# Shared feed-forward passes issued inside the attention's last steps, in one block of engine programs

## The chip, the cores and the metric

One core of one Trainium2 chip. The time is the device time of the whole kernel in microseconds, one launch; the median of several runs is given. Five engines work side by side, each through its own list of instructions in order: PE (TensorE, matrix products), DVE (VectorE), ACT (ScalarE), Pool (GpSimd) and SP (SyncE, which issues most of the DMAs). They wait for one another by semaphores.

## What is computed

A post-norm layer on x of 32 sequences x 256 tokens x 128 channels: differential attention with 16 heads of 8, then a mixture of experts (8 experts, the best 2 of each token) with a shared expert beside them, hidden size 512.

```python
x = layernorm(x + attn(x))       # two softmaxes per head, att1 - lam * att2, head norm, c_w
logits = x @ gate_w + gate_b
top_w, top_i = top_k(logits, 2);  gw = softmax(top_w)
out = sum over e of combine[:, e] * (gelu(x @ w1[e] + b1[e]) @ w2[e] + b2[e])
shared = gelu(x @ ws1 + bs1) @ ws2 + bs2
x = layernorm(x + out + shared)
```

## The kernel before

**Attention** (L238 on) is one block of programs, one per engine. It is a software pipeline over `B + 4` = 36 steps of 12 slots (`for i in range(B + 4): for s in range(SLOTS)`); in step i sequence i has its maxima taken, sequence i-1 its exponentials and its products with the values, i-2 its heads combined and normed, i-3 its output projection and residual, i-4 its layer norm, its gate logits and the store of its rows (x1) to DRAM. Each engine's list holds, in slot order, what it does for each of these. In the last three steps (33, 34, 35) only the tail of the last sequences is left: turn_x1 (L1092), gate (L1100), transpose_heads (L1070), project_out (L1082) on PE, variance (L828), residual (L835) and save_logits (L854) on DVE, heads_rstd (L526 on) and residual_rstd (L557 on) on Pool, normalize (L655) on ACT.

**Routes.** 8 tiles of 128 tokens (4 sequences) make a route; there are 8. `choose` (six parts, L150 to L170, on DVE) finds the best two experts, `exp_gap` (L136, ACT) and `share_out` (L184) their weights, `rank` (L175, L178, PE) counts, `place_records` and `name_slots` (L194 to L205, DVE) give each record a slot, and `scatter` (L130, Pool, 16 indirect DMAs) writes the records to `xs_dram`, sorted by expert. Routes 0 to 6 lie in the attention's steps; route 7 (`LAST`) is done in the feed-forward's block.

**Feed-forward** (L1197 on) is a second block. The block of the attention ends for all engines together before it starts. It has `PASSES` = 55 passes over 512 tokens: 16 shared ones and `NB` = 39 blocks of one expert each. `SH` = 6 shared passes stand ahead of the blocks, ten behind them. A pass q has four chunks k (chunk number c = 4q + k):
- PE: `turn_x(q+1)` (L1623, transposes) at k = 0, `turn_out(q-1)` (L1653) at k = 1, then `up(c+2)` and `down(c)`, three products each (L1614 to L1616)
- ACT: the gelu h (L1464), its rounded part h_hi (L1467), at k = 0 x_hi (L1438)
- DVE: h_lo (L1585), at k = 1 x_lo (L1485), at k = 0 save_y (yt, L1539), at k = 2 save_rows (L1550 for a block, L1553 for a shared pass)
- Pool: for a block, four indirect DMAs of its rows to `y_dram` (L1404)

Before the first chunk DVE does the six parts of `choose(LAST)`, in chunk 0 share_out, place and slots, and in chunk 2 `plan_blocks` (L1499 to L1529), which computes in `table` the expert and the first row of each block. On `table_done` SP issues eight stores of a blank tile behind each expert's last record (L1323), the weights of the first four blocks (L1307, 1 MB each), waits for the stores and for all scatters, and issues the rows of the first blocks (L1300).

Behind the blocks, from the fourth pass on (`LATE` = 3), each pass carries two of the 16 result groups in its chunks k = 1 and k = 3: SP loads both expert outputs (L1344), Pool adds them (y_both L1416, res L1420), DVE takes the statistics (L1560, L1564, L1567), Pool the reciprocal root (rstd, L1429), DVE the shift (L1572), ACT writes the normed rows (L1446), SP stores them (L1354). What is left of the groups behind the last pass follows without passes.

Of the kernel before, what the change touches and what calls it, by code (L numbers as in the profile page):

```python
# [8 lines left out]
H, HS = 16, 8  # L9
# [198 lines left out]
def build(nc, x, q1_w, q2_w, k1_w, k2_w, v_w, c_w, lambda_q1, lambda_k1, lambda_q2, lambda_k2,  # L208
          gate_w, gate_b, w1, b1, w2, b2, ws1, bs1, ws2, bs2, out):
    ctx = ExitStack()  # L210
    with ctx:
# [17 lines left out]
        with ExitStack() as own:  # L229
            attention(nc, lambda n, s, d=F32: own.enter_context(nc.sbuf_tensor(n, s, d)), sem, pairs, ident, bias,  # L230
                      route, t)
        feed_forward(nc, sb, sem, banks, ident, bias, route, t)


def attention(nc, sb, sem, banks, ident, bias, route, t):
# [19 lines left out]
    w_raw = sb("w_raw", [P, 4, C])  # L255
    w_hi = sb("w_hi", [P, 4, C], F32R)
    w_lo = sb("w_lo", [P, 4, C], F32R)
    vw = sb("vw", [P, H, DV])
    vw_sum = sb("vw_sum", [P, H])
    vw_hi = sb("vw_hi", [P, H * DV], F32R)  # L260
    vw_lo = sb("vw_lo", [P, H * DV], F32R)
    cw = sb("cw", [P, 2, C])
    lam_in = sb("lam_in", [P, 4, H * HS])
    lam_prod = sb("lam_prod", [P, 2, H * HS])
    lam_sum = sb("lam_sum", [P, 2, H])
# [3 lines left out]
    x_in = [sb(f"x_in{i}", [P, NQT, C]) for i in range(2)]  # L269
    x_res = sb("x_res", [P, NQT, C])  # L270
    xT_hi = sb("xT_hi", [P, T], F32R)
    xT_lo = sb("xT_lo", [P, T], F32R)
    part_hi = [sb(f"part_hi{i}", [P, 2 * T], F32R) for i in range(2)]
    part_lo = [sb(f"part_lo{i}", [P, 2 * T], F32R) for i in range(2)]
    q_stack = [sb(f"q_stack{i}", [P, QUADS, 2 * T], F32R) for i in range(4)]
    k_stack = [sb(f"k_stack{i}", [P, QUADS, 2 * T], F32R) for i in range(4)]
    maxima = [sb(f"maxima{i}", [P, NQT, 2, UNITS, 2, 2]) for i in range(2)]
    shift_rows = [sb(f"shift_rows{i}", [2 * UNITS * 2, T], F32R) for i in range(2)]
    v_aug = [sb(f"v_aug{i}", [P, NQT, H, 32]) for i in range(4)]
    probs = [sb(f"probs{i}", [P, 6, 2, 512]) for i in range(2)]  # L280
# [22 lines left out]
    bias_rows = sb("bias_rows", [CH + NE, P])  # L303

# [87 lines left out]
    blk = nc.Block()  # L392
    with blk as block:

        @block.sync
        def _(sp):
# [77 lines left out]
            sp.wait_ge(fw_stored, 32 * NE)  # L474

        @block.gpsimd
        def _(pool):
# [84 lines left out]
            for i in range(B + 4):  # L562
                for s in range(SLOTS):
# [12 lines left out]
                    for m, (later, slot) in enumerate(spots):  # L576
                        if s == slot and route_at(i - later) is not None:
                            if m == 0:
                                route.name_results(pool, route_at(i))
                            route.scatter(pool, route_at(i - later), m)  # L580

        @block.scalar
        def _(act):
# [84 lines left out]

            for n in range(2):
                fill_stack(n)  # L670
# [7 lines left out]
            for i in range(B + 4):  # L678
                for s in range(SLOTS):
# [44 lines left out]
                    if s == 10 and route_at(i + 1) is not None:  # L724
                        route.exp_gap(act, route_at(i + 1))

        @block.vector
        def _(dve):
# [129 lines left out]

            low_x(0)
# [4 lines left out]
            for i in range(B + 4):  # L864
                for s in range(SLOTS):
# [36 lines left out]
                    for later in (-1, 0):  # L902
                        if (later, s) in choices and route_at(i - later) is not None:
                            route.choose(dve, route_at(i - later), choices[later, s])
# [4 lines left out]
                    if s == 5 and route_at(i) is not None:  # L909
                        route.name_slots(dve, route_at(i))  # L910

        @block.tensor
        def _(pe):
# [196 lines left out]
            pe.wait_ge(consts_ready, 1)  # L1110
            turn_x(0)
# [4 lines left out]
            for i in range(B + 4):  # L1116
                for s in range(SLOTS):
# [43 lines left out]
                    if s == 11 and live(i - 1):  # L1161
                        transpose_y(i - 1, 1)


def feed_forward(nc, sb, sem, banks, ident, bias, route, t):
# [10 lines left out]
    SH = 6  # L1176
# [7 lines left out]
    w_block = [sb(f"w_block{i}", [P, 2, WC], F32R) for i in range(WS)]  # L1184
# [36 lines left out]
    res = [sb(f"res{i}", [P, TT, C]) for i in range(RING)]  # L1221
# [11 lines left out]
    up_bank, down_bank = banks[0:2], banks[2:4]  # L1233
# [51 lines left out]
    with nc.Block() as block:  # L1285

        @block.sync
        def _(sp):
            def load_shared(q):
                sp.dma_start(xin[q % XS][:, :, 0:C],  # L1290
                             x1_v[:, TT * group(q):TT * group(q) + TT, :]).then_inc(xin_loaded[q % XS], 16)

            def load_block(b):

                sp.wait_ge(row_done, SH + b - XS + 1)
                if b >= XS:
                    sp.wait_ge(y_stored[(b - XS) % 2], 16 * TT * ((b - XS) // 2 + 1))
                row = sp.value_load(table[0:1, 1, b:b + 1], min_val=0, max_val=ZERO_ROW)
                q = SH + b
                sp.dma_start(xin[q % XS][:], xs_dram[bass.ds(row, GT)].rearrange("(p k) c -> p k c", k=TT)  # L1300
                             ).then_inc(xin_loaded[q % XS], 16)

            def load_block_weights(b):

                wait(sp, yt_saved, SH + b - WS + 1 if b >= WS else 0)
                e = sp.value_load(table[0:1, 0, b:b + 1], min_val=0, max_val=E - 1)
                sp.dma_start(w_block[b % WS][:].bitcast(F32), t["w_parts"][1:NE][bass.ds(e, 1)].rearrange("o p k c -> p (o k) c")  # L1307
                             ).then_inc(w_in[b % WS], 16)

            load_shared(0)  # L1310
            sp.dma_start(w_shared[:].bitcast(F32), t["w_parts"][0]).then_inc(w_shared_in, 16)
            for q in range(1, min(XS, SH)):
                load_shared(q)
            sp.wait_ge(consts, 4)
            sp.dma_start(xs_dram[ZERO_ROW:ZERO_ROW + GT].rearrange("(p k) c -> p k c", k=TT), blank[:]
                         ).then_inc(zero_stored, 16)
            for q in range(XS, SH):
                sp.wait_ge(row_done, q - XS + 1)
                load_shared(q)
            sp.wait_ge(table_done, 1)  # L1320
            for e in range(E):
                end = sp.value_load(ends[0:1, e:e + 1], min_val=0, max_val=ZERO_ROW)
                sp.dma_start(xs_dram[bass.ds(end, GT)].rearrange("(p k) c -> p k c", k=TT), blank[:]  # L1323
                             ).then_inc(zero_stored, 16)
            for b in range(WS):
                load_block_weights(b)
            sp.wait_ge(zero_stored, 16 * (E + 1))
            for r in (LAST - 1, LAST):
                route.all_sent(sp, r)
            for b in range(WS):  # L1330
                load_block(b)
            for b in range(WS, NB):
                load_block_weights(b)
                load_block(b)

            for q in range(SH + NB, min(SH + NB + XS, PASSES)):
                sp.wait_ge(row_done, q - XS + 1)
                b = q - XS - SH
                sp.wait_ge(y_stored[b % 2], 16 * TT * (b // 2 + 1))
                load_shared(q)  # L1340
# [355 lines left out]
```

## Time and profile before

| | us |
|---|---|
| median of 3 runs | 1415.35 (1414.19 to 1417.13) |
| the profiled execution, own time | 1407.9 |
| its span, first to last instruction | 1406.2 |
| mean granted TensorE clock | 0.946 |
| busy: PE / DVE / ACT / Pool | 1219.7 / 1066.5 / 950.0 / 899.9 |
| last exponential of the attention starts | 917.0 |
| first gelu of the feed-forward | 974.85 |
| first gelu of an expert block | 1027.70 |

The profile is of one execution; its times are microseconds from its first instruction. Busy times of PE are modelled, since matmuls are pipelined. A granted clock of 1.00 is 2.4 GHz, 0.50 is 1.2 GHz.

### The profile page before, as it was taken

The page shows a single profiled execution, that of the slowest core. Times are in us where ns is not written, and L with a number is a line of the kernel's source. Part 1 is how long each engine was busy: PE and PEld are TensorE (multiplying, and loading weights), DVE is VectorE, ACT ScalarE, POOL GpSimd, SP SyncE. Part 2 cuts the span into 40 slices and gives each one's busy share as a digit, 9 for nine tenths or more (in the row PEclk, how much of TensorE's full clock was granted, in tenths as well). Part 3 has the DMA queues.
Part 4 walks back from the last instruction along what each step waited for, and adds up shares of the span by engine and source line. Part 5 has one row for each costly group of instructions (what it writes and reads, how often), then busy time and mean ns, then how long its engine had stood idle before and what let it go on. Part 6 is the DMA issues. An engine that isn't in the chain of part 4 may idle for free. (4 is left out here: it accounts for less than half of the span.)

```text
span 1406.2 us, 31205 instructions
## 1 busy us (share of the span) xinstructions
PE 1219.7 (87%) x10601; PEld 815.4 (58%) x10601; DVE 1066.5 (76%) x2409; ACT 950.0 (68%) x1484; POOL 899.9 (64%) x1446
## 2 busy tenths in 40 slices
PE   5889999899899989999898998843799999999874
PEld 3455556555555555555565555532577777777652
DVE  4677888878977988978988888423776667667897
ACT  1366777667766776767767667523588877888776
POOL 0256676688679678778778768763325555555576
PEclk9999999899999999999999999766899999999988
DMA  4312322332333224133223312013636666663453
GB/s 153 104 51 85 126 93 74 109 122 76 111 116 109 76 100 144 63 112 128 98 85 117 105 63 74 17 34 104 228 109 227 232 233 226 221 226 121 140 163 103
DMA packets 112229, 171.49 MB, mean 122 GB/s; under 512 B 13157, under 2 KB 61207, under 8 KB 106954
## 3 DMA queue, kind: packets, MB, share of 16 engines
q1 hardware_dynamic: 100554, 149.42, 31.1%
q0 software_dynamic: 9088, 16.94, 3.6%
q10 hardware_dynamic: 2432, 3.15, 0.6%
q8 instruction: 87, 1.43, 0.4%
q14 instruction: 68, 0.56, 0.1%
HBM read 78.83 MB, written 38.97 MB: 84 GB/s over the span
## 5 line engine op out<-in xcount | busy, mean ns | idle before, releaser
L805 DVE TENSOR_REDUCE maxima<-pair 128x2 f32<-128x512 f32 (+1 forms) x768 | 492.9, 683 | 127.7 <-PE pair L1008 126.6
L640 ACT ACTIVATE probs<-pair 128x1024 f32<-128x1024 f32 x384 | 392.5, 1022 | 109.3 <-PE pair L997 106.7
L505 POOL TENSOR_SCALAR_AFFINE_SELECT probs<-probs 128x512 f32<-128x512 f32 (+1 forms) x384 | 300.7, 791 | 190.4 <-ACT probs L640 188.2
L989 PE MATMUL pair<-k_stack,q_stack 31*128 31x256 f32 (+1 forms) x2048 | 223.4, 314 | 76.5 <-DVE maxima L805 48.6
L989 PEld LDWEIGHTS pair<-k_stack,q_stack 31*128 31x128 f32 x2048 | 153.3, 192 | 182.3 <-DVE maxima L805 130.1
L1404 POOL DMA_INDIRECT y_dram<-y_row,xin x156 | 153.7, 985 | 153.3 <-DVE y_row L1550 109.3
L1585 DVE TENSOR_TENSOR h_lo<-h,h_hi 128x512 fp32r<-128x512 f32 x220 | 164.3, 750 | 86.1 <-ACT h_hi L1467 86.0
L997 PE MATMUL pair<-q_stack,k_stack 32*128 32x128 f32 (+1 forms) x2048 | 222.9, 316 | 3.7 <-ACT probs L640 3.6
L1048 PE MATMUL pair<-probs,v_aug 128*32 128x512 f32 (+1 forms) x2048 | 205.7, 522 | 0.0
L1008 PE MATMUL pair<-causal,ident_bf 128*128 128x256 bf16 (+1 forms) x768 | 185.8, 325 | 0.0
L624 ACT ACTIVATE y_sb<-pair 128x512 f32<-128x512 f32 x128 | 76.5, 598 | 121.6 <-PE pair L1048 120.9
L130 POOL DMA_INDIRECT xs_dram<-rec,slot_i x128 | 129.2, 1009 | 41.9 <-issue 28.6
L997 PEld LDWEIGHTS pair<-q_stack,k_stack 32*128 32x128 f32 x2048 | 150.9, 193 | 7.8 <-ACT probs L640 4.5
L1467 ACT ACTIVATE h_hi<-h 128x512 fp32r<-128x512 f32 x220 | 139.0, 632 | 7.0
L1048 PEld LDWEIGHTS pair<-probs,v_aug 128*32 128x32 f32 x2048 | 55.5, 113 | 120.7 <-issue 111.7
L1464 ACT ACTIVATE h<-pair,bias_block 128x512 f32<-128x512 f32 x156 | 106.1, 680 | 0.1
L1438 ACT ACTIVATE x_hi<-pair 128x512 fp32r<-128x512 f32 x55 | 32.9, 599 | 85.0 <-PE pair L1623 85.0
L1059 PE MATMUL pair<-ident,y_sb 128*128 128x128 f32 x512 | 80.3, 280 | 2.1 <-ACT y_sb L624 2.0
L1614 PE MATMUL pair<-h_hi,w_block 128*128 128x512 f32 x156 | 65.7, 421 | 4.6
L1059 PEld LDWEIGHTS pair<-ident,y_sb 128*128 128x128 f32 x512 | 56.5, 141 | 21.5 <-ACT y_sb L624 10.5
L1614 PE MATMUL pair<-x_hi,w_block 128*128 128x512 f32 x156 | 68.4, 438 | 0.0
L1008 PEld LDWEIGHTS pair<-causal,ident_bf 128*128 128x128 bf16 x768 | 44.1, 98 | 37.7 <-issue 2.9
(205 smaller groups left out, 2388.8 us busy)
## 6 DMA issues: line engine op xcount, KB each, us to landing
w_block<-w_dram SPq DMA_DIRECT2D x39, 1024.0 KB, 5.0
q_stack<-part_hi SPq DMA_DIRECT2D x64, 256.0 KB, 2.7
k_stack<-part_hi SPq DMA_DIRECT2D x64, 256.0 KB, 3.0
xin<-xs_dram SPq DMA_DIRECT2D x39, 260.0 KB, 4.7
q_stack<-part_lo SPq DMA_DIRECT2D x32, 256.0 KB, 3.4
k_stack<-part_lo SPq DMA_DIRECT2D x32, 256.0 KB, 3.6
w_block<-y_dram SPq DMA_DIRECT2D x16, 512.0 KB, 4.2
w_dram<-fw_hi SPq DMA_DIRECT2D x9, 512.0 KB, 3.2
```

Of the source, the lines that this page charges most:

```text
L505: nc.gpsimd.affine_select(out=v, in_=v, compare_op=ALU.is_ge, fill=0.0, base=0, pattern=[[0, v.shape[1]], [1, P]], channel_multiplier=-1). ...
L640: nc.scalar.activation(probs[s // 6][:, s % 6].rearrange("p b q -> p (b q)"), exp_pair[:].rearrange("p b q -> p (b q)"), ACT.Exp, scale=SC ...
L805: nc.vector.reduce_max(dst, src, AX.X).then_inc(max_done, 1)
L989: mm(max_bank[(c + b) % 3][:, a * w:(a + 1) * w], q[r, g, at:at + P], k[r, g, m * T:m * T + w], start=(a == 0), stop=False, skip_group_che ...
L997: last = mm(exp_pair[:, b, a * w:(a + 1) * w], k[r, g, at:at + P], q[r, g, at:(m + 1) * T], start=(a == 0), stop=(a == (3 if both else 1)) ...
L1008: mm(dst, ident_bf[:], causal[:].unsqueeze(1).broadcast_to([P, dst.shape[1], P]), start=False, stop=True, skip_group_check=True).then_inc( ...
L1048: last = mm(dst, v_aug[n % 4][:, kt, 4 * g + u, :], rhs, start=(kt == 0), stop=(kt == 1))
L1059: last = nc.tensor.transpose(m_bank[:, k * P:(k + 1) * P], y_sb[g % 2][:, k * P:(k + 1) * P], ident[:])
L1404: nc.gpsimd.indirect_dma_start(y_dram[:], bass.IndirectOffsetOnAxis(ap=x[:, k, C:C + 1].bitcast(I32), axis=0), y_row[b % 2][:, k, :], None ...
L1467: nc.scalar.activation(h_hi[c % 4][:], h[c % 4][:], ACT.Copy).then_inc(hi_done, 1)
L1585: nc.vector.tensor_sub(h_lo[c % 4][:], h[c % 4][:], h_hi[c % 4][:]).then_inc(lo_done, 1)
L1614: mm(dst, a_lo, b_hi, start=first, stop=False)
```

## The change

- Both halves are one block: the feed-forward's five programs become generators (`yield` after each chunk), which the attention's programs advance by `next(later)` in 16 given slots of steps 33, 34 and 35 (five, seven and four slots; `passing`), behind the slot's own work, and run to their end after step 35. There is no common end of the attention's block.
- `EARLY` = 4 passes (16 chunks) run in those slots. SP issues the loads of shared passes 0 to 5 and the shared weights ahead of step 33, after the last score product, and goes on with the rest after step 35. Pool's feed-forward program follows its attention program.
- `SH` = 9: five more shared passes (chunks 16 to 35) stand ahead of the blocks, seven behind them. The route LAST lies in chunks 16 to 22 (`FIRST` = 16): two parts of choose in each of chunks 16, 17, 18, exp_gap in 18, rank on PE after chunk 19, share, place and slots in 20, plan_blocks in 22.
- Passes 0 to 4 share one PSUM bank for down, so that down of pass q waits for save_y of pass q - 1.
- SBUF: tensors that are dead after the attention's third last step are freed for the feed-forward's; the weights of the blocks (w_block) and the results (res) lie over one of the probability tiles and the values.

```diff
-    SH = 6
+    SH = 9
+    EARLY = 4
+    FIRST = HC * EARLY
...
+    passing = [(B + 1, s) for s in (4, 5, 8, 10, 11)] + [(B + 2, s) for s in (0, 2, 4, 5, 8, 10, 11)] + \
+        [(B + 3, s) for s in (0, 2, 4, 5)]
...
+            later = ffn.sync(sp)
             for i in range(B + 4):
+                if i == B + 1:
+                    sp.wait_ge(exp_ready, 2 * SLOTS * B)
+                    sp.wait_ge(fw_stored, 32)
+                    sp.wait_ge(x1_stored, 16 * (B - 3))
+                    next(later)
...
+                    if (i, s) in passing:
+                        next(later)
+            for _ in later:
+                pass
...
-    up_bank, down_bank = banks[0:2], banks[2:4]
+    up_bank = banks[0:2]
+    down_bank = lambda q: banks[2 + q % 2] if q > EARLY else banks[2]
...
+                if FIRST <= c < FIRST + 3:
+                    for part in range(2):
+                        route.choose(dve, LAST, 2 * (c - FIRST) + part)
+                if c == FIRST + 4:
+                    route.share_out(dve, LAST)
+                    route.place_records(dve, LAST, rank_ps)
+                    route.name_slots(dve, LAST)
+                if c == FIRST + 6:
+                    plan_blocks()
...
                 if k == 0:
-                    wait(pe, yt_saved, q - 1)
+                wait(pe, yt_saved, q - 1 if q > EARLY else q)
...
+                if c == FIRST + 3:
+                    route.rank(pe, LAST, rank_ps)
```

## Rows read from the trace of the kernel before

**Rows 1.** The page, part 1: busy time, share, instructions.
```profile
PE 1219.7 (87%) x10601; PEld 815.4 (58%) x10601; DVE 1066.5 (76%) x2409; ACT 950.0 (68%) x1484; POOL 899.9 (64%) x1446
```
**Rows 2.** Window of two steps: length, PE, PEld, DVE, ACT, POOL busy, clock, DMA, GB/s.
```profile
933.00:950.00 17.00, 4.73 (x18) 3.63 (x18) 1.34 (x6) 2.28 (x5) 13.22 (x17) 0.50 0.18 59
```
**Rows 3.** Timeline at the block boundary: start, length, engine, line, idle before it.
```profile
967.29 0.25 POOL L119 IOTA rec<- 128x8 int32 x2 [9.49 <-POOLq L393]
...
970.34 1.11 PE L1623 MATMUL pair<-ident,xin 128*128 128x128 f32 x4 [15.68 <-DMA xin<-x_dram]
```
**Rows 4.** Timeline: turn_x of passes 3+1 and 5+1, first gelu of an expert block.
```profile
1009.03 0.60 PE L1623 MATMUL pair<-ident,xin 128*128 128x128 f32 x4
...
1022.75 0.60 PE L1623 MATMUL pair<-ident,xin 128*128 128x128 f32 x4
...
1027.70 0.69 ACT L1464 ACTIVATE h<-pair,bias_block 128x512 f32<-128x512 f32 x1
```
**Rows 5.** Timeline of the tail: save_y of two passes, Pool's group operations.
```profile
1361.95 0.75 DVE L1539 TENSOR_SCALAR yt<-pair,bias 128x512 f32<-128x512 f32 x1
...
1373.26 0.75 DVE L1539 TENSOR_SCALAR yt<-pair,bias 128x512 f32<-128x512 f32 x1
...
1389.58 1.28 POOL L1416 TENSOR_TENSOR y_both<-w_block 128x512 f32<-128x512 f32 x1
1390.93 1.61 POOL L1420 TENSOR_TENSOR res<-racc,y_both 128x512 f32<-128x512 f32 x1
...
1397.80 1.02 POOL L1429 TENSOR_TENSOR rstd<-veps,minus_half 128x4 f32<-128x4 f32 x1 [0.16 <-DVE veps L1567]
```
**Rows 6.** Timeline, PE: the rank of route 6 in step 33.
```profile
924.48 0.35 PE L178 MATMUL pair<-both,ones 128*128 128x64 bf16 x8
```
**Rows 7.** Timeline: table load, gelu and h_lo of the first chunk.
```profile
972.11 1.28 ACT L1464 ACT_TABLE_LOAD   x1
974.85 0.69 ACT L1464 ACTIVATE h<-pair,bias 128x512 f32<-128x512 f32 x1 [1.46 <-PE pair L1616]
...
976.23 0.69 DVE L1585 TENSOR_TENSOR h_lo<-h,h_hi 128x512 fp32r<-128x512 f32 x1 [3.42 <-ACT h_hi L1467]
```
**Rows 8.** Timeline, PE: turn_x1 and project_out in step 34.
```profile
942.63 0.69 PE L1092 MATMUL pair<-ident,rec 128*128 128x128 f32 x2 [11.24 <-ACT rec L655]
...
946.45 2.07 PE L1082 MATMUL pair<-cw,yT 128*128 128x128 f32 x8 [0.69 <-ACT yT L635]
```
**Rows 9.** Timeline: DVE's variance, Pool's first step of the residual's rstd.
```profile
926.16 0.68 DVE L828 TENSOR_REDUCE y_var<-y_sq 128x32 f32<-128x512 f32 x1
...
940.02 0.24 POOL L557 TENSOR_SCALAR z_veps<-z_mv 128x2 f32<-128x2 f32 x1
```
**Rows 10.** Timeline, DVE: first and last of choose, slots, first and last of the plan.
```profile
967.31 0.22 DVE L150 TENSOR_REDUCE top<-logits 128x8 f32<-128x64 f32 x1 [12.44 <-PEq L393]
...
970.23 0.22 DVE L170 TENSOR_TENSOR both<-picked 128x64 bf16<-128x64 f32 x1
...
978.48 0.17 DVE L205 CAST slot_i<-slot 128x16 int32<-128x16 f32 x1
...
980.50 0.22 DVE L1499 CAST steps<-steps_i 128x128 f32<-128x128 int32 x1
...
992.05 0.48 DVE L1529 TENSOR_REDUCE bias_block<-full 128x39 f32<-128x312 f32 x1
```
**Rows 11.** SP's issues behind the plan; landing (us) of block 0's rows, block 4's.
```profile
993.56 8.14 SPq L1323 DMA_DIRECT2D xs_dram<-blank  x8
...
1007.11 13.67 SPq L1300 DMA_DIRECT2D xin<-xs_dram  x4
...
xin<-xs_dram SPq DMA_DIRECT2D x1, 260.0 KB, 9.8
...
xin<-xs_dram SPq DMA_DIRECT2D x1, 260.0 KB, 4.5
```
**Rows 12.** Window behind the plan, columns as in rows 2.
```profile
993.00:995.00 2.00, 1.81 (x5) 1.42 (x6) 0.86 (x3) 0.00 (x0) 1.39 (x3) 0.50 0.38 140
```

More of the change, by code:

```diff
@@ L228, in build, with late, attention @@
         route = Routing(nc, sb, sem)
[L229 to L235, printed above, removed]
+        late_at = (nc.sbuf_base + 31) // 32 * 32
+        sb("late", [P, 40 * 256])
+        def late(name, shape, at, dt=F32):
+            return nc.alloc_sbuf_tensor_at(name, shape, dt, offset=late_at + 1024 * at)
+        programs = lambda: feed_forward(nc, sb, sem, banks, ident, bias, late, route, t)
+        attention(nc, sb, sem, pairs, ident, bias, late, route, t, programs)
+def attention(nc, sb, sem, banks, ident, bias, late, route, t, programs):
     ROWS = 4 * HS - 1
@@ L725, in _ @@
                         route.exp_gap(act, route_at(i + 1))
+                    if (i, s) in passing:
+                        next(later)
+            for _ in later:
+                pass
         @block.vector
@@ L910, in _ @@
                         route.name_slots(dve, route_at(i))
+                    if (i, s) in passing:
+                        next(later)
+            for _ in later:
+                pass
         @block.tensor
@@ L1162, in _, with feed_forward @@
                         transpose_y(i - 1, 1)
-def feed_forward(nc, sb, sem, banks, ident, bias, route, t):
+                    if (i, s) in passing:
+                        next(later)
+            for _ in later:
+                pass
+class Programs:
+    pass
+def feed_forward(nc, sb, sem, banks, ident, bias, late, route, t):
     NE = E + 1
@@ L1183, in feed_forward @@
     w_shared = sb("w_shared", [P, 2, WC], F32R)
-    w_block = [sb(f"w_block{i}", [P, 2, WC], F32R) for i in range(WS)]
+    w_block = [late(f"w_block{i}", [P, 2, WC], 8 * i, F32R) for i in range(WS)]
     xin = [sb(f"xin{i}", [P, TT, ROW]) for i in range(XS)]
@@ L1220, in feed_forward @@
     y_sum = [sb(f"y_both{i}", [P, TT, C]) for i in range(2)]
-    res = [sb(f"res{i}", [P, TT, C]) for i in range(RING)]
+    res = [late(f"res{i}", [P, TT, C], 32 + 2 * i) for i in range(RING)]
     stats = sb("stats", [P, TT, 6])
@@ new lines, in scalar, with high_x, normalize @@
+    def scalar(act):
+        def high_x(q):
+            act.wait_ge(xt_ready, q + 1)
+            wait(act, up_ready, HC * (q - 1))
+            nc.scalar.activation(x_hi[q % 2][:], xt_bank, ACT.Copy).then_inc(xh_done, 1)
+        def normalize(g):
+            act.wait_ge(res_ready, g + 1)
+            if g >= 2:
+                act.wait_ge(out_stored[g % 2], 16 * (g // 2))
+            for k in range(TT):
+                last = nc.scalar.activation(out_sb[g % 2][:, k, :], res[g % RING][:, k, :], ACT.Identity,
+                                            scale=rstd[g % RING][:, k:k + 1], bias=shift[g % RING][:, k:k + 1])
+            last.then_inc(out_done, 1)
+        high_x(0)
+        for q in range(PASSES):
+            for k in range(HC):
+                c = HC * q + k
+                act.wait_ge(up_ready, c + 1)
+                wait(act, lo_done, c - 3)
@@ new lines, in scalar @@
+                    bias_k = bias_block[:, k, b:b + 1]
+                    if b == 0 and k == 0:
+                        act.wait_ge(table_done, 1)
+                else:
+                    bias_k = bias[:, k:k + 1]
+                nc.scalar.activation(h[c % 4][:], up_bank[c % 2], ACT.Gelu, bias=bias_k).then_inc(gelu_done, 1)
+                act.wait_ge(gelu_done, c + 1)
+                wait(act, down_done, c - 3)
+                nc.scalar.activation(h_hi[c % 4][:], h[c % 4][:], ACT.Copy).then_inc(hi_done, 1)
```

687 lines of the change are left out of this document (332 added, 355 removed).

## The prediction

> **What bounds the kernel now.** The page first: PE is busy 87% of the span [rows 1], so work that merely changes place is worth only the holes that it fills. The stages by window and the timeline show two holes. In the attention's last steps PE does 4.73 us of work in 17 us at the low level of its clock [rows 2]; the first matmul of the feed-forward at 970.34 comes after 15.68 us without one, and Pool sits 9.49 us at the end of the block with every other engine [rows 3]. The second hole is on DVE: while it plans the blocks PE waits. The rest is two tight loops: an expert pass takes 6.86 us (1009.03 to 1022.75 is two), and in the end each pass that also closes two result groups takes 11.31 us [rows 4, 5]. There DVE is the full engine, not PE.
>
> The change leaves the number of passes (55) and every pass's work alone. So I place three points against the before trace: the start of chunk 16 (the first chunk behind the attention's last step), the first expert gelu (before: 1027.70 [rows 4]), and the tail. All sums are made in the profiled execution: span 1406.2, own time 1407.9, which is 7.4 us under the median 1415.35; I add the difference found to the median.
>
> **Part 1, four passes in the slots of the last three steps.** The first chunk enters PE's stream behind the last route's rank matmuls, which end at 924.83 [rows 6]. Its inputs are there: SP issues seven loads (one of them the 1 MB of shared weights) once the last exponential is through, about 917, and the residual load of sequence 30 behind them is needed only some 20 us later. What the first chunk costs is a serial chain, of which the before trace has a copy: turn_x at 970.34 to the end of h_lo 0 at 976.92, then down, 7.7 us in all with the wait for the weights left out [rows 3, 7]. The table load of 1.28 us lies beside PE's work in it.
>
> A chunk after that has no row in this setting. Bounds: 1.72 us, the steady pass over four [rows 4], and 2.9 us, gelu 0.69, h_hi 0.63, h_lo 0.69 and down 0.87 end to end without overlap [rows 7]. ACT can run its part of a chunk ahead, DVE and PE can't, because between the chunks stand attention operations in a fixed order on every engine. I take 2.3, the middle. Fifteen of them are 34.5 us. PE's own remainder of the attention stays on the path: turn_x1, gate, transpose_heads and project_out took 942.63 to 948.52 at 1.2 GHz [rows 8]; I take 4.5 us at the higher level, twice, and 1.8 us for the last sequence's turn_x1 and gate. Sum: 924.8 + 7.7 + 34.5 + 9.0 + 1.8 = 977.8, and 1.2 us for stretches at the low clock: DVE reaches chunk 16 at **979.0**. With chunks at 1.72 it would be 970, at 2.9 it is 988.
>
> The other queues: Pool's heads_rstd of the last sequence waits for DVE's variance (926.16 before [rows 9]), which now stands behind the first two chunks' h_lo, some 8 us later, and all 16 scatters of route 6 move with it. Pool had the residual's rstd at 940.02 [rows 9]; at 948 it is still ready before PE's project_out and DVE's statistics of the last sequence (966), so Pool does not set the end. Its late scatters (to about 974) are covered by passes. The block boundary is gone: that is Pool's 9.49 us [rows 3], and it is inside the sum, because chunk 16 follows step 35 directly.
>
> **Part 2, five passes beside the last route.** Before, the route's choice was 3.1 us of DVE ahead of everything (967.31 to 970.45). Now it lies in chunks 16 to 18, share and slots in chunk 20, the plan in chunk 22. Six chunks at 1.72 are 10.3 us; DVE adds 3.1 for the choice and 1.8 for share, place and slots (976.92 to 978.65 [rows 7, 10]), ACT two table loads of 1.28 each (the exponential of chunk 18 stands between gelus; before it stood ahead of them), of all which 2.6 us fits in DVE's and ACT's free time: 15.2 us. The plan itself is unchanged, 980.50 to 992.53 [rows 10]. Table done: 979.0 + 15.2 + 12.0 = **1006.2**.
>
> This is where the change costs. After the table SP still issues eight clearing stores (8.14 us), four weight loads and then the first block's rows at 1007.11, which land 9.8 us later behind 4 MB of weights [rows 11]: 24.4 us after the table. PE asks for these rows at turn_x of the first expert pass. Before, 18 chunks lay between the plan and that point (1022.75, 5.8 us of slack). Now ten do: turn_x(9) stands at chunk 32, which answers to 1009.03 of before, 16.5 us after the table [rows 4, 10]. PE therefore waits 24.4 - 16.5 = **7.9 us**. A wait of 10 us before left the clock at 0.50 afterwards [rows 12]; PE's products from 993.19 to 996.5 ran at half speed, 1.65 us more. From turn_x to the first gelu of that pass is 4.95 us (1022.75 to 1027.70). First expert gelu: 1006.2 + 24.4 + 1.65 + 4.95 = **1037.2, 9.5 us later than before**. The last route's sixteen scatters, issued every 1.27 us behind the slots, would be through near 1012, before the clearing stores, and do not decide. Bounds for this wait: 2.6 us if the rows land after 4.5 us, as the load of block 4 does [rows 11], to about 10.
>
> **Part 3, seven passes behind the blocks instead of ten.** The first three close no group in either kernel. Before, seven passes at 11.31 closed 14 groups; now four close 8. So three passes with their six groups go: 3 x 11.31 = 33.9 us [rows 5]. The six groups come back behind the last pass. Pool sets their rate: y_both 1.28, res 1.61, rstd 1.02 and gaps of 0.16, 4.07 us each [rows 5]; DVE's and ACT's share of a group fit beside it. 6 x 4.07 = 24.4. **Tail: 9.5 us shorter.** Bounds: 3.75 us a group (with res at 1.26) to 4.4 (rstd 1.40): 11.4 to 7.5 us gained.
>
> The 39 expert passes between are the same on both sides; the SBUF aliases (weights over probabilities and values) and the single down bank of the first passes cost one 0.75 us DVE step per early pass, in the 2.3 above.
>
> Sum: +9.5 - 9.5 = 0.0. Predicted 1415.4.
>
> **A rule weighed.** The two table loads stand in the sum at the 1.28 us of the row. The Trainium skill ("ScalarE: Activation LUTs", section "What ACT_TABLE_LOAD costs") says that each switch also drains the engine, some 1.38 us, 2.66 us in all; by that page the two switches would add 2.8 us more. Whether it is so no row here shows, since the one switch of the trace [rows 7] ends in a wait for PE.
>
> **The rivals.**
> (1) *Faster*: the interleaved chunks overlap better, 1.9 us each (15 x 0.4 = 6 us), or the first block's rows land after 5 us rather than 9.8 (5 us and the cold start). Either gives -6: 1409. For it: ACT is ahead in most chunks; against it: the 4 MB ahead of the rows are the same as before.
> (2) *Slower*: PE stays at 1.2 GHz through the interleaved stretch. Clock 0.50 in 933 to 950 speaks for it, PE at over 70% busy in my schedule against it. Up and down of a chunk then take 1.3 us more PE time, of which about half is on the path: 16 x 0.6 = 9.6 us less the 1.2 that I have: +8.4, 1424. It decides from a mean granted clock below about 0.75 in 925 to 977, or a chunk above 2.5 us.
> (3) *ACT stands still behind each table load*: in the one switch of the trace 1.46 us pass between the load's end (973.39) and the gelu (974.85) [rows 7]; there PE's first product ended at the same moment, which speaks for PE as the cause. If it is the load's own, two switches on the path of chunks 18 and 19 add 2.9: 1418.
> (4) *The change doesn't do what it says*: the passes push the attention's end back by their full 27.4 us; chunk 16 then starts at 970.34 - 15.68 + 27.4 = 982.1, 3.1 us later than forecast: 1418.5. It lies inside the range.
>
> **How the numbers follow.** A measurement of this kernel tells about 0.2%, 2.8 us, from no change. Forecast 0.36 (within 2.8 us); faster rival 0.32; clock rival and (4) 0.24; switches 0.08. Faster by over 0.2%: 0.32; within: 0.36; slower: 0.32. The range takes rival 1 and most of rival 2: 1407 to 1423, with about 0.2 left outside; the forecast alone reaches from 1412.6 to 1418.2.
>
> **What would show it.** Chunk 16's h_lo at 979 (before: first h_lo 976.23); the table finished about 1006; PE idle some 8 us ahead of turn_x of the first expert pass, ended by the DMA of its rows, with the clock low afterwards; first expert gelu near 1037; groups at 4.07 us behind the last pass, and the time from the first expert gelu to the end 9.5 us shorter than the 378.5 of before. I am wrong if the DMA wait is missing, if chunk 16 comes before 973 or after 985, or if the closing groups run at another pace.

## The result, and the profile after

| | before | change |
|---|---|---|
| median, side by side | 1411.08 (7 runs) | 1402.76 (7 runs) |
| ratio | | 0.9939 [0.991, 0.9968] |
| profiled execution, own time | 1407.9 | 1401.18 |
| its span | 1406.2 | 1399.4 |
| mean granted clock | 0.946 | 0.951 |

The change is faster by 0.6% and lies under the forecast range of 1407 to 1423. The page of the profile, part 1, and of part 2 the lines of PE and of its clock:

```profile
PE 1214.9 (87%) x10601; PEld 813.5 (58%) x10601; DVE 1063.1 (76%) x2409; ACT 952.9 (68%) x1486; POOL 900.2 (64%) x1446
...
PE   5889999899899989999998998878679999999960
...
PEclk9999999999999999999999999789899999999985
```

The work is the same as in [rows 1]; ACT has two instructions more (table loads). What moved is read at four marks: the end of the last rank in the attention's steps (row L178), chunk 16's h_lo, the last operation of the plan, the first gelu of an expert block. The timeline of the changed kernel, PE, DVE and ACT:

```profile
922.68 0.35 PE L178 MATMUL pair<-both,ones 128*128 128x64 bf16 x8
...
974.83 0.69 DVE L1627 TENSOR_TENSOR h_lo<-h,h_hi 128x512 fp32r<-128x512 f32 x1 [0.40 <-ACT h_hi L1510]
...
1000.55 0.48 DVE L1571 TENSOR_REDUCE bias_block<-full 128x39 f32<-128x312 f32 x1
...
1024.43 1.11 PE L1668 MATMUL pair<-ident,xin 128*128 128x128 f32 x4 [6.83 <-DMA xin<-xs_dram]
...
1031.23 0.69 ACT L1507 ACTIVATE h<-pair,bias_block 128x512 f32<-128x512 f32 x1
```

Two profiles of the changed kernel have this rank's end (its row's start + 0.35) at 923.03 and 916.82, but from there to the end they take 476.4 and 476.8 us; the marks between differ by up to 1.0 us. So I compare from the rank's end ("rank" below); that leaves out what the attention itself did in one execution. In every stretch the forecast was somewhat too long:

| stretch, us | before | forecast | after |
|---|---|---|---|
| rank to chunk 16's h_lo | | 54.2 | 51.8 |
| chunk 16 to the table done | | 27.2 | 26.2 |
| table to first expert gelu | 35.2 | 31.0 | 30.2 |
| rank to first expert gelu | 102.9 | 112.4 | 108.2 |
| first expert gelu to end | 378.5 | 369.0 | 368.2 |
| rank to end | 481.4 | 481.4 | 476.4 |

(Table done before: 992.53. End: the span.) Ahead of the expert blocks the kernel lost 5.3 us where I had 9.5; behind them it gained 10.3 where I had 9.5. The windows show what the clock did, and PE's wait (columns as in [rows 2]):

```profile
925.00:930.00 5.00, 4.99 (x14) 4.01 (x15) 1.85 (x6) 3.02 (x6) 0.00 (x0) 0.50 0.04 12
...
940.00:950.00 10.00, 7.68 (x36) 5.43 (x36) 6.16 (x12) 4.65 (x9) 8.39 (x11) 0.98 0.15 47
950.00:960.00 10.00, 7.74 (x40) 5.34 (x41) 3.51 (x6) 6.62 (x13) 4.86 (x5) 1.00 0.16 53
...
1018.00:1025.00 7.00, 0.57 (x3) 0.57 (x4) 0.39 (x1) 0.00 (x0) 0.00 (x0) 0.81 1.01 415
1025.00:1028.00 3.00, 3.00 (x10) 2.31 (x9) 1.24 (x2) 2.38 (x4) 0.00 (x0) 0.50 0.22 84
```

From 940 on PE is at 2.4 GHz in a stretch where [rows 2] had 0.50, and the mean granted clock of 925 to 977 is 0.92, over the 0.75 that the prediction had set as the limit: rival 2 is out. Behind the 6.83 us wait it is at 1.2 GHz, as forecast; during the wait the DMA engines are full (share 1.01, 415 GB/s). SP's timeline says with what:

```profile
1002.04 8.37 SPq L1369 DMA_DIRECT2D xs_dram<-blank  x8
...
1011.19 3.72 SPq L1352 DMA_DIRECT2D w_block<-w_dram  x4
...
1015.81 3.67 SPq L1345 DMA_DIRECT2D xin<-xs_dram  x4
```

The first block's rows are issued at 1015.81, behind four loads of 1 MB, and PE starts on them at 1024.43. In the kernel before the rows were issued at 1007.11 [rows 11], and PE came for them only at 1022.75 [rows 4].

ACT's two table switches, in chunk 18 and behind it:

```profile
977.20 0.63 ACT L1510 ACTIVATE h_hi<-h 128x512 fp32r<-128x512 f32 x1
977.85 1.28 ACT L136 ACT_TABLE_LOAD   x1
...
979.30 0.21 ACT L136 ACTIVATE gap<-gap 128x8 f32<-128x8 f32 x1 [0.17 <-DVE gap L163]
...
979.53 1.28 ACT L1507 ACT_TABLE_LOAD   x1
980.82 0.69 ACT L1507 ACTIVATE h<-pair,bias 128x512 f32<-128x512 f32 x1
```

The load starts 0.02 us behind the end of h_hi, and the next gelu 0.01 us behind the end of the second load. Rival 3 is out: the switch costs 1.28 us and nothing more. The Trainium skill ("ScalarE: Activation LUTs", section "What ACT_TABLE_LOAD costs") adds a drain of 1.38 us; the measurement decides, and shows none here.

The tail, Pool's timeline behind the last pass:

```profile
1373.28 1.26 POOL L1461 TENSOR_TENSOR y_both<-w_block 128x512 f32<-128x512 f32 x1
...
1374.62 1.26 POOL L1465 TENSOR_TENSOR res<-racc,y_both 128x512 f32<-128x512 f32 x1
...
1376.04 1.02 POOL L1474 TENSOR_TENSOR rstd<-veps,minus_half 128x4 f32<-128x4 f32 x1 [0.16 <-DVE veps L1609]
...
1377.03 1.26 POOL L1461 TENSOR_TENSOR y_both<-w_block 128x512 f32<-128x512 f32 x1
```

A group takes 3.75 us (1373.28 to 1377.03), not 4.07: res is 1.26 here against 1.61 in [rows 5], where a chunk of the last pass was still running beside it (the last section has its row). A pass with two groups still takes 11.33 (save_y 1331.33, 1342.67, 1354.00).

### The profile page after: what moved, and what is told of

It reads as the page before. It is cut to its first block, busy times and chain, and to the rows that moved or that the text cites. A ratio compares the mean times of both kernels' runs of the same rounds, so it can differ in the third digit from the quotient of the medians.

```text
span 1399.4 us, 31198 instructions
## 1 busy us (share of the span) xinstructions
PE 1214.9 (87%) x10601; PEld 813.5 (58%) x10601; DVE 1063.1 (76%) x2409; ACT 952.9 (68%) x1486; POOL 900.2 (64%) x1446
## 4 chain that ended last, share of the span: by engine, by line
PE 46%; DVE 22%; issue 11%; ACT 9%; POOL 9%; DMA 1%; SPq 1%; ACTq 0%; POOLq 0%; DVEq 0%
DVE maxima L835 10%; PE pair L1083 10%; PE pair L1024 6%; PE pair L1043 5%; PE pair L1659 5%; PE pair L1661 4%; PE pair L1660 4%; PE pair L1032 3%; ACT h L1507 2%; DVE h_lo L1627 2%; PE pair L1094 2%; ACT h_hi L1510 2%; POOL res L1465 2%; POOL y_both L1461 2%; PE pair L1117 2%
## 5 line engine op out<-in xcount | busy, mean ns | idle before, releaser
L1449 POOL DMA_INDIRECT y_dram<-y_row,xin x156 | 153.9, 987 | 148.0 <-DVE y_row L1592 108.7
L529 POOL TENSOR_SCALAR_AFFINE_SELECT probs_early<-probs_early 128x512 f32<-128x512 f32 (+1 forms) x192 | 151.9, 796 | 135.2 <-ACT probs_early L665 133.6
L665 ACT ACTIVATE probs_late<-pair 128x1024 f32<-128x1024 f32 x192 | 196.5, 1023 | 55.2 <-PE pair L1032 54.4
L665 ACT ACTIVATE probs_early<-pair 128x1024 f32<-128x1024 f32 x192 | 195.9, 1020 | 54.5 <-PE pair L1032 53.1
L1627 DVE TENSOR_TENSOR h_lo<-h,h_hi 128x512 fp32r<-128x512 f32 x220 | 159.5, 728 | 94.5 <-ACT h_hi L1510 94.5
L529 POOL TENSOR_SCALAR_AFFINE_SELECT probs_late<-probs_late 128x512 f32<-128x512 f32 (+1 forms) x192 | 149.6, 791 | 52.1 <-ACT probs_late L665 51.3
L1083 PE MATMUL pair<-probs_early,v_aug 128*32 128x512 f32 (+1 forms) x1024 | 107.2, 541 | 0.0
L1083 PE MATMUL pair<-probs_late,v_aug 128*32 128x512 f32 (+1 forms) x1024 | 95.8, 492 | 0.0
L1094 PEld LDWEIGHTS pair<-ident,y_sb 128*128 128x128 f32 x512 | 56.4, 141 | 21.6 <-ACT y_sb L649 10.3
```

What stands on the lines that cost most here:

```text
L529: nc.gpsimd.affine_select(out=v, in_=v, compare_op=ALU.is_ge, fill=0.0, base=0, pattern=[[0, v.shape[1]], [1, P]], channel_multiplier=-1). ...
L665: nc.scalar.activation(probs[s // 6][:, s % 6].rearrange("p b q -> p (b q)"), exp_pair[:].rearrange("p b q -> p (b q)"), ACT.Exp, scale=SC ...
L1083: last = mm(dst, v_aug[n % 4][:, kt, 4 * g + u, :], rhs, start=(kt == 0), stop=(kt == 1))
L1094: last = nc.tensor.transpose(m_bank[:, k * P:(k + 1) * P], y_sb[g % 2][:, k * P:(k + 1) * P], ident[:])
L1449: nc.gpsimd.indirect_dma_start(y_dram[:], bass.IndirectOffsetOnAxis(ap=x[:, k, C:C + 1].bitcast(I32), axis=0), y_row[b % 2][:, k, :], None ...
L1627: nc.vector.tensor_sub(h_lo[c % 4][:], h[c % 4][:], h_hi[c % 4][:]).then_inc(lo_done, 1)
```

## The experiments

My theory after the result: the gain is the common end of the blocks that is gone; the interleaving itself brings little, because the passes beside the attention stretch the path nearly as much as they save behind it; and the wait for the first rows eats a further 7 us. The rival: the interleaved passes bring most of the gain. "Rank to end" is given for each; the change has 476.4.

**One block, nothing interleaved, six shared passes ahead.**

```diff
-    passing = [(B + 1, s) for s in (4, 5, 8, 10, 11)] + ...
-    SH = 9
-    EARLY = 4
+    passing = []
+    SH = 6
+    EARLY = 0
```

> Only the block boundary goes: one block, no pass in the attention's slots (EARLY = 0, passing empty), 6 passes ahead of the expert blocks and 10 behind them as before. Theory (the parts of the change add up by their own prices; the boundary is one of them): PE's first turn_x comes right behind the last gate, 15.7 us earlier than in the kernel before; the choice of the last route inside chunks 0 to 2 gives back 2.5 us, two table loads 1.3 us, the rows of the first expert block come about 1 us late; tail unchanged. About 12 us faster than before, more than the whole change (-6.8 us in its profiled execution). Rival (the boundary is cheap, what ended it, Pool's last scatters and the first loads, is waited for elsewhere, and the interleaved passes earn the gain): within 3 us of before.

Measured: 1396.44 against 1408.85 of the kernel before, 0.9911 [0.9882, 0.9941]; rank to end 470.3, 11.1 under before's 481.4 and 6.1 under the change. The timeline of this kernel, the rank, PE's waits, the first feed-forward transpose and the first expert gelu:

```profile
921.58 0.35 PE L178 MATMUL pair<-both,ones 128*128 128x64 bf16 x8
...
939.73 0.69 PE L1126 MATMUL pair<-ident,rec 128*128 128x128 f32 x2 [11.24 <-ACT rec L679]
...
949.57 0.69 PE L1126 MATMUL pair<-ident,rec 128*128 128x128 f32 x2 [3.96 <-ACT rec L679]
...
951.60 1.09 PE L1667 MATMUL pair<-ident,xin 128*128 128x128 f32 x4
...
1013.45 0.69 ACT L1506 ACTIVATE h<-pair,bias_block 128x512 f32<-128x512 f32 x1
```

turn_x starts straight behind the last gate; before it stood idle for 15.68 us there [rows 3]. The first h_lo comes 16.2 us earlier behind the rank than before (35.25 against 51.4), and 11.4 us of it are left at the first expert gelu (91.5 against 102.9), since the last route's choice now lies between chunks. The boundary alone earns more than the whole change. The rival falls. What is called the boundary here is the common end of the block together with the loads of the first passes, which SP could issue only behind it and now issues before step 33; the two were not tried apart.

**The same with nine shared passes ahead**, so that only the interleaving is undone.

```diff
-    passing = [(B + 1, s) for s in (4, 5, 8, 10, 11)] + ...
-    EARLY = 4
+    passing = []
+    EARLY = 0
```

> The change without the interleaving alone: one block, nine passes ahead of the expert blocks and seven behind, but none of them in the slots of the attention's last steps. Theory: the fourth pass ends 11.5 us later than in the change (four passes of 6.86 behind the last gate against 16 chunks between it and the step before), but 24 chunks instead of 10 now lie between the plan and the first expert's turn_x, so the wait for its rows (6.8 us) and the slow clock behind it (1.65 us) vanish: about 3 us slower than the change, 4 us faster than before; against e1 it has three more passes in front (+20.6) and 11.4 less in the tail, so some 9 us slower than e1. Rival (the interleaving is what the change earns): 12 us or more slower than the change, 5 or more slower than before.

Measured: 1406.35, 0.9976 [0.9959, 0.9992]; rank to end 477.9. The interleaving of four passes is worth 1.5 us in this kernel, where the wait for the rows takes most of it back (below). The first expert gelu is at rank + 111.0 against 108.2 in the change and 91.5 in the kernel with six: three passes moved ahead cost 19.5 us there and shorten the tail by 11.85 (378.75 to 366.9). They trade at a loss: a pass ahead of the blocks costs up to its 6.86 us [rows 4], behind them, where it takes over two groups, only 11.33 - 2 x 3.75 = 3.8.

**One pass more ahead, four interleaved.** It puts a further pass between the plan and the first rows.

```diff
-    SH = 9
+    SH = 10
```

> The change with ten passes ahead of the blocks (SH = 10) and six behind. Theory: PE's wait of 6.8 us for the rows of the first expert block is empty time, so a tenth pass of 6.86 us fits into it: first expert gelu 1.7 us earlier (no slow clock behind a wait), tail shorter by 11.33 - 2 x 3.75 = 3.8 us; about 5.4 us faster than the change, 12 us than before. Rival (the wait is not for the table chain but for the DMA queue's order, and follows the pass that asks): the wait stays, +6.86 - 3.8 = 3 us slower than the change.

Measured: 1398.72, 0.9926 [0.9899, 0.9952]; rank to end 470.35, 6.0 less than the change. First expert gelu at rank + 106.35, 1.85 earlier although a pass stands in front of it, and the tail is 4.2 shorter (364.0). The pass fits into the wait for the rows, which shows the wait from the other side.

**The rows ahead of the weights**, the wait's cause taken away.

```diff
-        for b in range(WS):
-            load_block_weights(b)
         sp.wait_ge(zero_stored, 16 * (E + 1))
...
             load_block(b)
+            load_block_weights(b)
```

> The change, with SP issuing for each of the first four blocks its rows and then its weights, instead of four weight loads of 1 MB ahead of all rows. Theory: the rows of block 0 are issued about 11.5 us after the table instead of 14.8 and land in about 4 us instead of 8.6, 15 to 16 us after the table, just before turn_x asks (16.5): no wait of PE for rows, at most 2 us for the weights of block 0; 6 to 8 us faster than the change, 13 to 15 than before. Rival (the shares of the 16 DMA engines decide, not the order of issue): the rows land as late as before, no difference from the change.

Measured: 1395.01, 0.9897 [0.9871, 0.9922]; rank to end 469.6, 6.8 less than the change. SP's timeline of this kernel, then PE's:

```profile
1007.88 0.37 SPq L1345 DMA_DIRECT2D xin<-xs_dram  x1
1009.03 0.36 SPq L1352 DMA_DIRECT2D w_block<-w_dram  x1
...
1013.68 0.60 PE L1667 MATMUL pair<-ident,xin 128*128 128x128 f32 x4
```

There is no wait ahead of turn_x, and it takes 0.60 us, not 1.11: the clock had not fallen there. In the change the wait is 6.83 us, and turn_x to gelu takes 6.80 (1024.43 to 1031.23) instead of the 4.95 here (1013.68 to 1018.63), 1.85 for the cold clock; I had 7.9 and 1.65. From the table to the first expert gelu it is 22.6 us (rank + 78.95 to + 101.5) against 30.2. So 7.6 of these 8.7 us came back; in the first 9.3 us of PE's work behind the plan (996.70 to 1006.00) the granted clock was 0.67 here, against 0.79 in the change's first 8.3 (1001.70 to 1010.00).

**The same edit in the kernel before**, where PE comes for the rows later.

> The kernel before with only the order of SP's issues changed (rows ahead of weights for the first four blocks). Theory: 18 chunks stand between its plan and the first expert pass, the rows have 5.8 us of slack, so the order is off the path: same as before within 0.2%. Rival (the order helps by itself, wherever the plan stands, for instance through less crowded DMA engines): 6 to 8 us faster, as in e4.

Measured: 1408.95 against 1409.67, 0.9984 [0.9964, 1.0004]; rank to end 481.1 against 481.4. The order of the loads costs nothing here, where 18 chunks lie between the plan and the first expert pass.

**Fewer passes ahead, one block, rows first.**

```diff
+    passing = []
+    SH = 5
+    EARLY = 0
```

> One block, no pass in the attention's slots, only five passes ahead of the blocks and eleven behind, and the rows of the first blocks issued ahead of their weights. Theory (each pass has a price by its place: 6.86 us ahead of the blocks, 3.8 behind them, 4.1 interleaved as measured between e1 and the change): against e1 one pass less in front, -6.9, and its 1.1 us of waiting for rows, +3.8 in the tail: 4 us faster than e1, 16 faster than before (ratio 0.988), and some 3 us faster than e4, the same with four interleaved passes. Rival (interleaved work is hidden work): slower than e4 by the 10 us and more that four passes take anywhere else.

Measured: 1397.53, 0.9916 [0.989, 0.9942]. The first expert gelu is at rank + 84.75, 6.8 under the kernel with six: the pass, but not the 1.1 us of waiting that I had besides. The tail did not do what was expected: 388.25 against 378.75, 9.5 us for one pass more. DVE's timeline, save_y of the last passes:

```profile
1357.99 0.74 DVE L1579 TENSOR_SCALAR yt<-pair,bias 128x512 f32<-128x512 f32 x1
...
1369.20 0.74 DVE L1579 TENSOR_SCALAR yt<-pair,bias 128x512 f32<-128x512 f32 x1
...
1377.27 0.75 DVE L1579 TENSOR_SCALAR yt<-pair,bias 128x512 f32<-128x512 f32 x1
```

There are 16 groups; with eleven passes behind the blocks, 15 of them already close in passes, so the eleventh pass has one group to take over rather than two. The price of 3.8 holds only while there are groups left to trade. My expectation extended it past that point. By this reckoning the pass costs 11.33 - 3.75 = 7.6 us; where the other 1.9 come from is open. Pool stands still 2.75, 4.41 and 4.12 us ahead of its last three res (1362.96, 1371.67, 1380.05), and what it waits for the trace does not show.

**Two passes interleaved, where PE stands idle**, seven ahead, rows first.

```diff
+    passing = [(B + 1, 10), (B + 1, 11), (B + 2, 0), (B + 2, 2), (B + 2, 4), (B + 3, 2), (B + 3, 4), (B + 3, 5)]
+    SH = 7
+    EARLY = 2
```

> Two interleaved passes instead of four (EARLY = 2, SH = 7, rows ahead of weights), with their eight chunks only where PE stood idle in e1: (33,10), (33,11), (34,0), (34,2), (34,4), (35,2), (35,4), (35,5), behind the statistics that Pool waits for. Theory (interleaved passes are dear because their chunks stand ahead of the variance, on which Pool's chain of scatters waits): the two passes cost about 2 us each instead of 4.1: 3 to 4 us faster than e5. Rival (a chunk costs its own latency chain wherever it stands): 4.1 each, no gain over e5.

> e6 once more, beside the three on one chip: 0.984 of before, 461.9 us from the rank mark to the end.

Measured: 1388.44, 0.9844 [0.9815, 0.9873], and again 1387.38, 0.985 [0.9822, 0.9878]; rank to end 461.9 and 461.3. This has the lowest median of all versions, 21 us under the kernel before. Its first expert gelu stands at rank + 86.05, 1.3 us behind the kernel with five passes ahead and none interleaved. So two whole passes cost 1.3 us together when they lie in the idle stretches that the one-block kernel shows (11.24 and 3.96 us). I had expected 2 us each and a gain of 3 to 4 us over the kernel with five; it was 11.1 from rank to end, because the tail is 12.4 shorter (388.25 to 375.9). The rank, where the first of them starts and the first expert gelu, in the timeline of this kernel, and a window of it:

```profile
924.82 0.35 PE L178 MATMUL pair<-both,ones 128*128 128x64 bf16 x8
...
929.75 1.70 PE L1116 MATMUL pair<-cw,yT 128*128 128x128 f32 x7
931.24 1.06 PE L1666 MATMUL pair<-ident,xin 128*128 128x128 f32 x4
...
1011.22 0.69 ACT L1505 ACTIVATE h<-pair,bias_block 128x512 f32<-128x512 f32 x1
```

```profile
940.00:950.00 10.00, 7.61 (x36) 5.52 (x37) 3.01 (x7) 5.74 (x12) 7.98 (x11) 1.00 0.16 53
```

and the same place in PE's timeline of the changed kernel:

```profile
922.90 0.70 PE L1668 MATMUL pair<-ident,xin 128*128 128x128 f32 x4
...
938.61 1.91 PE L1117 MATMUL pair<-cw,yT 128*128 128x128 f32 x8
```

In the change the first pass starts straight behind the rank and the output projection of step 33 comes 15.6 us behind it; here the projection keeps its place (4.6 us behind the rank's end) and the pass follows.

**Is it the number of passes or their slots?** Three kernels, all with the rows first. Theory A says that early slots delay the attention's own chain (DVE's variance for Pool moved from 926.16 [rows 9] to 931.62). Theory B says that the idle stretches hold two passes, and that the third and fourth pay full price wherever they stand. Four passes, later slots (against the rows-first kernel):

```diff
+    passing = [(B + 1, 10), (B + 1, 11)] + [(B + 2, s) for s in (0, 1, 2, 4, 5, 8, 10, 11)] + [(B + 3, s) for s in range(6)]
```

> e4 (four interleaved passes, nine in front, rows ahead of weights) with its sixteen chunks moved to slots from (33,10) on, none ahead of the variance. Theory A (the place ahead of the variance made the interleaving dear): four passes for about 3 us as in e6 per pass, 10 us or more faster than e4. Theory B (PE's two idle stretches of the last steps, 11.2 and 4.0 us in e1, hold about two passes; what is more costs its full 6.86): table done 77 to 78 us behind the last rank matmul of step 33 instead of 79.0, so 1 to 2 us faster than e4 and 8 slower than e6.

Two passes, the change's own first eight slots (against the kernel above):

```diff
+    passing = [(B + 1, s) for s in (4, 5, 8, 10, 11)] + [(B + 2, s) for s in (0, 2, 4)]
```

> e6 (two interleaved passes) with its eight chunks in the change's first eight slots, (33,4) to (34,4), two of them ahead of the variance. Theory A (place): Pool's chain starts 9 us later and with it the residual of the last sequence; table done some 68 us behind the rank mark instead of 63.75, 4 us slower than e6. Theory B (capacity alone): same as e6, because the hole of 11.2 us is still filled by the same eight chunks.

Three passes, eight ahead (the down bank's parity turned round, since EARLY is odd):

```diff
+    passing = [(B + 1, 10), (B + 1, 11)] + [(B + 2, s) for s in (0, 2, 4, 8, 10, 11)] + [(B + 3, s) for s in (0, 2, 4, 5)]
+    SH = 8
+    EARLY = 3
...
-    down_bank = lambda q: banks[2 + q % 2] if q > EARLY else banks[2]
+    down_bank = lambda q: banks[2 + (q + 1) % 2] if q > EARLY else banks[2]
```

> Between e6 and e9: three interleaved passes (EARLY = 3, SH = 8) in twelve slots from (33,10) on, rows ahead of weights. Theory B (capacity): table done 6 to 7 us later than in e6 (70.5 behind the rank mark), tail shorter by 3.8: 2.5 to 3 us slower than e6. Theory A (place): table done 1 us later than in e6, 3 us faster than e6.

| kernel (rows first) | median | ratio | table, from rank | expert gelu, from rank | tail | rank to end |
|---|---|---|---|---|---|---|
| change's slots, 4 passes | 1395.01 | 0.9897 | 78.95 | 101.5 | 368.1 | 469.6 |
| later slots, 4 passes | 1389.45 | 0.9853 [0.9822, 0.9883] | 76.2 | 97.5 | 367.2 | 464.7 |
| idle stretches, 3 passes | 1390.22 | 0.9866 [0.9839, 0.9894] | 69.9 | 92.5 | 372.2 | 464.7 |
| idle stretches, 2 passes | 1388.44 | 0.9844 | 63.8 | 86.05 | 375.9 | 461.9 |
| change's slots, 2 passes | 1389.88 | 0.9868 [0.9843, 0.9893] | 65.9 | 87.2 | 376.4 | 463.6 |
| none, 5 ahead | 1397.53 | 0.9916 | 62.4 | 84.75 | 388.25 | 473.0 |

Both have a part in it. The slots are worth 1.7 us from rank to end with two passes and 4.9 with four; A had expected more of both, B less. The number gives the bulk: from two passes to three the table comes 6.1 us later and the tail shortens by 3.7, and from three to four it is again 6.3 later and the tail shorter by 5.0. That is B's number, nearly the full price of 6.86. The four best medians lie within 2 us, which these runs do not part; the order is by the stretch behind the rank.

**The change once more**, beside these.

> The changed kernel itself, unaltered, beside the other kernels of this call on one chip: 0.994 of before, from where e5 and e6 are read. In its profile the time from the last rank matmul of step 33 to the end is 476.4 us if the scatter between executions lies ahead of that point, as the six profiles so far say (that mark stood anywhere from 917.1 to 924.8).

Measured: 1403.13 against 1409.67, 0.9954 [0.9935, 0.9973]; rank to end 476.8, with the rank ended at 916.82 instead of 923.03. The stretch behind the mark repeats within 0.4 us, the one ahead of it differs by 6.2. Chunk 16's h_lo is at rank + 52.8 here (51.8 in the first profile), the table at 78.9 (78.0), the first expert gelu at 108.7 (108.2).

## Why the prediction was wrong

**The sum failed in its sizes, and they erred to the same side.** The wait, the cold clock behind it and the marks came where the prediction had them. The largest single miss is the base on which the sum of 0.0 was set: 1415.35, the median of three runs. It was 4.3 us too high, and the range, which began 8 us below the forecast, had no term for it. About 1411.08 it would have begun at 1402.7, right at the measured time. The other 8.3 us are the change, of which the profiles show 5.0 behind the rank, in four terms of 0.8 to 2.4 us.

- *Chunk 16 at 979.0*: 974.83, of which 1.8 us is the rank's own mark in that execution. The first h_lo (928.08) came 5.05 us behind the rank, 0.85 sooner than the copy in [rows 3, 7]; turn_x took 0.70 us there against 1.11 in the copy, and the rest isn't told apart (the table load lies beside PE's work in both). From there the sixteen chunks took 46.75 us. The 12.0 that I had for the attention's remainder and the clock are not measured apart; if they hold, 34.75 are left, 2.17 a chunk. The second profile gives 47.78, or 2.24 (h_lo at 921.80 and 969.58). The forecast amounts to 2.27 in the same reckoning (930.7 to 979.0). So the price of 2.3, the middle of the bounds and without a row of its own, was close, and this term missed by 2.4 us in one profile and 1.4 in the other.
- *Chunk 16 to table, 27.2*: 26.2. *Table done at 1006.2*: 1001.03.
- *The rows 24.4 us after the table*: 1024.43 - 1001.03 = 23.4. The wait was 6.83, not 7.9, because the rows landed after 8.6 us, not 9.8. The mechanism, its place and the cold clock behind it are shown, and taken away by the rows-first kernel.
- *First expert gelu at 1037.2*: 1031.23; against the rank 4.2 us less than forecast. The term "+9.5" was +5.3. The cold clock cost 1.85 us rather than 1.65.
- *Tail -9.5*: -10.3. Three passes of 11.33 are gone (34.0 against 33.9), and from the last save_y to the end it is 36.1 us instead of 12.3 (1363.28 to 1399.4; before 1393.88 to 1406.2): 23.8 for six groups, where I had 24.4. Groups ran at 3.75 us, the low end of my bounds, except where the row of them begins and ends: the 4.07 was read from a res of 1.61 with a chunk of the last pass beside it, and behind the last pass there is none.
- *The base*: with four runs more its median is 1411.08, and beside the later kernels it had 1408.7 to 1409.7 in 11 to 23 runs. Of the 12.6 us by which the time missed, 4.3 are this base and 8.3 the change, and by the later medians more of it, 5.7 to 6.7, would be base. The profiled execution's 1407.9, which I had noted as 7.4 under the median, was nearer to them.

Summed: the stretches give -5.0 where I had 0.0; the medians give -8.3 and, in the repeat, -6.5. The -5.0 lies inside the intervals of both (some -12.7 to -4.5 and -9.2 to -3.8), so nothing more need be explained. A further part ahead of the rank can't be told. In the twelve profiles of kernels with one block the rank ends between 916.6 and 925.2, at 922.1 in the mean; in the two with a block for each half at 924.83 and 926.74. Whether the new program does something for the attention ahead of the rank stays open: it wasn't tried, and the scatter is larger than the difference.

**The rivals.** Faster (1409, chance 0.32) had both causes right in kind: cheaper chunks, by 0.1 us or less rather than 0.4, and an earlier landing, by 1.2 us rather than 5. The clock rival fell by the windows, the switch rival by ACT's rows. "I am wrong if the closing groups run at another pace" came true: 3.75, not 4.07. The fourth, that the passes push the attention's end back in full, was not so far off: a four-pass kernel reaches its first h_lo behind step 35 at rank + 51.8, the one without any at rank + 35.25 (957.18), so 16.55 us for four passes, 4.1 each out of 6.86. That saves 2.7 us a pass, 10.9 in all, but the plan then has four passes fewer behind it, and the wait with its cold clock takes 7.6 back: 3.3 left, of which 2.8 show in the first expert gelu (rank + 108.2 against + 111.0) and 1.5 at the end.

**What I did not see** is what the sum hides: unlike parts inside it. The boundary alone was worth -11.1, three more passes ahead of the blocks cost +7.6 (470.3 to 477.9), and the interleaving gave -1.5: together the measured -5.0. I had priced the boundary inside "chunk 16 follows step 35 directly" and never apart. [rows 8] already had the idle stretch of 11.24 us that the best kernel fills.

## What to carry to other kernels

Price each part of a combined change alone, against the same mark, even where one sum would do: a gain and a loss of the same size look like nothing. Work that is moved into another phase was nearly free here up to the idle time of the engine that runs it, read as its waits in the timeline (15 us, two passes for 1.3 us), and cost nearly its full price from then on (6.1 and 6.3 us of 6.86). When a producer moves closer to its consumer, look at the order of its queue: 260 KB of rows behind 4 MB of weights cost 6.8 us that putting them first gave back.

## What the runs showed of the hardware

- *DVE stood still behind Pool.* DVE's shift, a tile of 128x4, took 1.22 us while Pool's y_both ran, and 0.16 without. DVE's timeline of the changed kernel; at the last of these groups Pool's additions are over:

```profile
1377.09 1.22 DVE L1614 SCALAR_TENSOR_TENSOR shift<-mv,rstd 128x4 f32<-128x4 f32 x1 [1.13 <-POOL rstd L1474]
...
1388.34 1.22 DVE L1614 SCALAR_TENSOR_TENSOR shift<-mv,rstd 128x4 f32<-128x4 f32 x1 [1.13 <-POOL rstd L1474]
...
1392.09 0.16 DVE L1614 SCALAR_TENSOR_TENSOR shift<-mv,rstd 128x4 f32<-128x4 f32 x1 [1.13 <-POOL rstd L1474]
```

  In the group at 1377 the shift starts at 1377.09, 0.06 us behind y_both (1377.03, 1.26 long), and ends 0.02 us behind it, at 1378.31. The Trainium skill ("SBUF — State Buffer", section "Who interferes with whom") calls it an exclusive lock on a shared pair of ports: the operation that comes second waits for the whole of the first. The trace agrees with it. DVE's statistics (L1602) run beside res in the closing groups (0.86 us from 1374.49, res from 1374.62), and res keeps its 1.26. Inside the passes it is DVE's h_lo that meets Pool, and both lose. DVE's timeline of the kernel before, beside Pool's y_both (1389.58 to 1390.86) and res (1390.93 to 1392.54) of [rows 5]:

```profile
1389.02 2.39 DVE L1585 TENSOR_TENSOR h_lo<-h,h_hi 128x512 fp32r<-128x512 f32 x2
...
1391.33 1.24 DVE L1572 SCALAR_TENSOR_TENSOR shift<-mv,rstd 128x4 f32<-128x4 f32 x1
```

  Of the two h_lo the first takes 0.68 us; the second starts at 1389.6 beside y_both, takes 1.79 and ends 0.5 us behind it. Pool's res, which starts before this h_lo is over, takes 1.61 instead of 1.26, and DVE's shift ends with res. In the pass from 1339.30 to 1350.62 two h_lo (1.24 and 1.80 us, not 0.69) and two shifts (1.24 each, not 0.16) hold DVE for 3.8 us more than they take alone (an estimate from these rows), of its 11.0 busy ones: a part of the price of a pass with two groups. The prediction said that DVE's part of a group fits beside Pool's: Pool still sets the pace, but this small operation does not run beside it.
- *The order of the queue moved the landing.* The same rows landed 8.6 us after their issue behind four weight loads, with the DMA engines full at 415 GB/s; with the rows ahead of them, issued at 1007.88, PE came for them at 1013.68 and did not wait at all.
